# Finishing a unit's result within the next unit, in a routed feed-forward kernel

## What was changed

The six finishing operations, the copy of the token numbers and the addition of `keep` leave their place behind the multiplication with `prob` and stand in `finish_previous`, called in the next unit behind the split of its hidden rows, `total`, `lower` and `prob`, and ahead of `normalise`. It always works on 4 blocks of 128 rows; for a half unit the token numbers of the unused blocks are set out of range. A call behind the last unit finishes that one. GpSimd's scatter (`send_previous`) shifts by a unit likewise, and the split of an expert's next weights now waits for the second products of the expert before. The first call finds a zero result with no tokens. `nobody` and the unused `h_at` move `hhi` and `hlo` to other places in SBUF.

```diff
--- before.py
+++ after.py
@@ -970,10 +970,12 @@
     keep = sb("keep", [P, KEEP, SUB, D], F32)
     blank = t["blank"]
     token = sb("u_token", [P, SUB], I32)
+    nobody = sb("nobody", [P, SUB], I32)
     hn = sb("hn", [P, SUB, D], F32)
     xhi = sb("xhi", [P, KD, UNIT], F32R)
     xlo = sb("xlo", [P, KD, UNIT], F32R)
     hm = sb("hm", [P, KF, UNIT], F32)
+    sb("h_at", [P, 16], F32)
     hhi = sb("hhi", [P, KF, UNIT], F32R)
     hlo = sb("hlo", [P, KF, UNIT], F32R)
     ex = sb("ex", [P, SUB, E], F32)
@@ -1016,8 +1018,9 @@
     kept = sem("u_kept")
     scales_ready = sem("scales_ready")
     step = sem("u_step")
-    SEED = dict(y_clear=1, kept=1, prob_ready=1, hid_ready=KF, y_read=1, y_ready=KEEP,
-                split=2)
+    SEED = dict(y_clear=1, kept=1, prob_ready=1, hid_ready=KF, y_read=1, y_ready=KEEP - 1,
+                split=2, step=1)
+    NOBODY = 1 << 20
 
     w1_at = lambda w, b, k, f: w[:, b, k * F + f * P:k * F + (f + 1) * P]
     w2_at = lambda w, b, f: w[:, b, WF + f * D:WF + (f + 1) * D]
@@ -1135,10 +1138,25 @@
                 gather(first)
             load_weights(1)
 
+            def send_previous(u, subs):
+
+                pool.wait_ge(y_ready, u + 1 + SEED["y_ready"])
+                pool.nop(nofuse=True)
+                for s in range(subs):
+                    pool.indirect_dma_start(
+                        out=out[:, :], out_offset=bass.IndirectOffsetOnAxis(ap=token[:, s:s + 1], axis=0),
+                        in_=yo[:, s, :], in_offset=None, bounds_check=N - 1, oob_is_err=False,
+                    ).then_inc(y_sent, 16 * SUB // subs)
+                pool.wait_ge(y_sent, 16 * SUB * (u + 1))
+                pool.nop(nofuse=True)
+
             def expert(e, buf, begin, end):
 
 
                 if not (isinstance(e, int) and e == E - 1):
+                    if not (isinstance(e, int) and e == 0):
+                        pool.wait_ge(second_done, begin)
+                        pool.nop(nofuse=True)
                     split_weights(e + 1, 1 - buf)
                 if not (isinstance(e, int) and e >= E - 2):
                     pool.wait_ge(split, 2 * (e + 2))
@@ -1147,20 +1165,13 @@
 
                 def unit(u, subs):
                     gather(u + LEAD)
-                    pool.wait_ge(y_ready, u + 1 + SEED["y_ready"])
-                    pool.nop(nofuse=True)
-                    for s in range(subs):
-                        pool.indirect_dma_start(
-                            out=out[:, :], out_offset=bass.IndirectOffsetOnAxis(ap=token[:, s:s + 1], axis=0),
-                            in_=yo[:, s, :], in_offset=None, bounds_check=N - 1, oob_is_err=False,
-                        ).then_inc(y_sent, 16 * SUB // subs)
-                    pool.wait_ge(y_sent, 16 * SUB * (u + 1))
-                    pool.nop(nofuse=True)
+                    send_previous(u, SUB)
                     pool.sem_inc(y_clear, 1)
 
                 units(pool, e, begin, end, unit)
             experts(pool, expert)
             last_unit = pool.value_load(first_unit[0:1, E:E + 1], min_val=E, max_val=E * (UMAX + 1))
+            send_previous(last_unit, SUB // 2)
             pool.wait_ge(gathered, 16 * SUB * (last_unit + LEAD))
             pool.nop(nofuse=True)
 
@@ -1172,7 +1183,7 @@
 
                 act.wait_ge(gathered, 16 * SUB * (u + 1))
                 if not isinstance(u, int):
-                    act.wait_ge(y_ready, u + (1 - KEEP + SEED["y_ready"]))
+                    act.wait_ge(y_ready, u + (2 - KEEP + SEED["y_ready"]))
                     act.nop(nofuse=True)
                 act.activation(own[:, u % KEEP], rec[:], ACT.Copy)
                 act.activation(keep[:, u % KEEP], x1[:], ACT.Copy).then_inc(kept, 1)
@@ -1238,6 +1249,25 @@
                 v.wait_ge(xhi_ready, u + 1)
                 v.tensor_tensor(xlo[:], ps_T[:], xhi[:].bitcast(F32), ALU.subtract).then_inc(x_ready, 1)
 
+            def finish_previous(u, c, subs):
+
+                used = slice(0, subs)
+                old = (u + (KEEP - 1)) % KEEP
+                v.wait_ge(step, u * PER + SEED["step"])
+                v.tensor_scalar(finite[:, used], y[:, used], 0.0, 0.0, ALU.mult, ALU.is_equal)
+                v.tensor_scalar(low[:, used], y[:, used], 0.0, -HUGE, ALU.is_lt, ALU.mult).then_inc(step, c.inc())
+
+                v.wait_ge(y_clear, u + SEED["y_clear"])
+                v.tensor_copy(token[:], own[:, old, :, TOKEN].bitcast(I32))
+                v.tensor_scalar(yo[:, used], y[:, used], 0.0, HUGE, ALU.is_gt, ALU.mult).then_inc(step, c.inc())
+                v.wait_ge(step, c.now())
+                v.tensor_tensor(yo[:, used], yo[:, used], low[:, used], ALU.add).then_inc(step, c.inc())
+                v.wait_ge(step, c.now())
+                v.nop(nofuse=True)
+                v.copy_predicated(yo[:, used], finite[:, used], y[:, used]).then_inc(step, c.inc())
+                v.wait_ge(step, c.now())
+                v.tensor_tensor(yo[:, used], yo[:, used], keep[:, old, used], ALU.add).then_inc(y_ready, 1)
+
             def expert(e, buf, begin, end):
                 v.tensor_copy(b2e[:], b2b[:, bass.ds(e, 1), :].rearrange("p o d -> p (o d)")).then_inc(b2_own, 1)
                 v.wait_ge(b2_own, e + 1)
@@ -1245,7 +1275,7 @@
 
                 def unit(u, subs):
                     cols = slice(0, subs * P)
-                    c = Count(u * PER)
+                    c = Count(u * PER + SEED["step"])
                     for f in range(KF):
                         v.wait_ge(hhi_ready, KF * u + (f + 1))
                         v.tensor_tensor(hlo[:, f, cols], hm[:, f, cols], hhi[:, f, cols].bitcast(F32), ALU.subtract)\
@@ -1254,43 +1284,38 @@
                     v.wait_ge(ex_ready, u + 1)
                     v.tensor_reduce(total[:], ex[:], AX.X, ALU.add).then_inc(step, c.inc())
                     lower(u + 1)
-                    normalise(u + 2)
                     v.wait_ge(step, c.now())
                     v.reciprocal(prob[:], total[:]).then_inc(prob_ready, 1)
+                    finish_previous(u, c, SUB)
+                    normalise(u + 2)
 
                     v.wait_ge(second_done, u + 1)
-                    used = slice(0, subs)
                     for s in range(subs):
                         last = v.tensor_tensor(y[:, s, :], ps_Y[:, s, 0:D], b2e[:], ALU.add)
                     last.then_inc(y_read, 1)
+
+                    if subs < SUB:
+                        v.tensor_copy(own[:, u % KEEP, subs:SUB, TOKEN].bitcast(I32), nobody[:, subs:SUB])
                     v.wait_ge(prob_ready, u + 1 + SEED["prob_ready"])
                     v.wait_ge(y_read, u + 1 + SEED["y_read"])
                     for s in range(subs):
                         last = v.tensor_scalar(y[:, s, :], y[:, s, :], prob[:, s:s + 1], None, ALU.mult)
                     last.then_inc(step, c.inc())
-                    v.wait_ge(step, c.now())
-
-                    v.tensor_scalar(finite[:, used], y[:, used], 0.0, 0.0, ALU.mult, ALU.is_equal)
-                    v.tensor_scalar(low[:, used], y[:, used], 0.0, -HUGE, ALU.is_lt, ALU.mult).then_inc(step, c.inc())
-
-                    v.wait_ge(y_clear, u + SEED["y_clear"])
-                    v.tensor_copy(token[:], own[:, u % KEEP, :, TOKEN].bitcast(I32))
-                    v.tensor_scalar(yo[:, used], y[:, used], 0.0, HUGE, ALU.is_gt, ALU.mult).then_inc(step, c.inc())
-                    v.wait_ge(step, c.now())
-                    v.tensor_tensor(yo[:, used], yo[:, used], low[:, used], ALU.add).then_inc(step, c.inc())
-                    v.wait_ge(step, c.now())
-                    v.nop(nofuse=True)
-                    v.copy_predicated(yo[:, used], finite[:, used], y[:, used]).then_inc(step, c.inc())
-                    v.wait_ge(step, c.now())
-                    v.tensor_tensor(yo[:, used], yo[:, used], keep[:, u % KEEP, used], ALU.add).then_inc(y_ready, 1)
                     assert c.n == PER, c.n
 
                 units(v, e, begin, end, unit)
+            v.memset(y[:], 0.0)
+            v.memset(keep[:, KEEP - 1], 0.0)
+            v.memset(nobody[:], NOBODY)
+            v.memset(own[:, KEEP - 1, :, TOKEN:TOKEN + 1].bitcast(I32), NOBODY).then_inc(step, SEED["step"])
             normalise(0)
             lower(0)
             normalise(1)
             v.wait_ge(b2_loaded, 16)
             experts(v, expert)
+            last_unit = v.value_load(first_unit[0:1, E:E + 1], min_val=E, max_val=E * (UMAX + 1))
+            c = Count(last_unit * PER + SEED["step"])
+            finish_previous(last_unit, c, SUB // 2)
 
         @block.tensor
         def _(pe):
```

## The program it belongs to

```python
N, D, F, E = 50000, 256, 1024, 8
x = x + gnn(layernorm(x))                      # gather, weigh, add up by source
h = layernorm(x)
probs = softmax(h @ gate_w + gate_b)           # (N, E)
idx = argmax(probs); prb = probs[idx]
pos = place of the token among those of its expert
kept = pos < C                                 # C = ceil(1.25 * N / E)
hmid = relu(buf @ w1[e] + b1[e])               # buf: tokens of expert e
ybuf = hmid @ w2[e] + b2[e]
y = ybuf[idx, pos] * (prb * kept)
y = nan_to_num(y, nan=0.0, posinf=10000.0, neginf=-10000.0)
x = x + y                                      # float32 throughout
```

## Baseline

| what | value |
|---|---|
| time, median of 3 runs (lowest to highest) | 3386.58 us (3382.61 to 3402.73) |
| the profiled execution: time, span | 3379.09 us, 3377.5 us |
| busy: PE, DVE, ACT, POOL | 2864.8, 2206.2, 1635.7, 1879.1 us |
| 1350 to 3377.5 us, the expert phase's main part: PE busy | 1992.23 of 2027 us |
| granted TensorE clock there | 1.00 (0.91 in the last 77 us) |
| blocks of `hm` computed | 736, 8 to a unit: 92 units |
| scatters of 128 rows | 348, 4 to a unit and 2 to a half unit |

### One profiled run, no edit

How to read it: one execution, slowest core, us unless ns; L and a number is a source line. 1 busy time by engine, 2 the same in 40 slices (tenths; PEclk the granted TensorE clock), 3 DMA queues, 4 the chain that set the end, 5 groups by cost and what they waited for, 6 DMA issues and landing times.

```text
span 3377.5 us, 63438 instructions
## 1 busy us (share of the span) xinstructions
PE 2864.8 (85%) x19982; PEld 2609.5 (77%) x19983; DVE 2206.2 (65%) x5548; ACT 1635.7 (48%) x2924; POOL 1879.1 (56%) x1680
## 2 busy tenths in 40 slices
PE   5623433379999957999999999999999999999998
PEld 4523333269999956989889988989899899898987
DVE  7743534367877735677776766677766776767766
ACT  3321212146655624555655555555555555655554
POOL 6788888747777765436354334536434454335333
PEclk8766666656756658999999999999999999999999
DMA  9544444377776712112111111212111121111111
GB/s 379 152 73 76 74 79 83 46 274 238 271 243 236 262 41 89 51 39 72 39 60 59 45 44 46 69 35 70 47 48 45 42 69 49 43 43 47 41 46 45
DMA packets 182242, 321.97 MB, mean 95 GB/s; under 512 B 97649, under 2 KB 124348, under 8 KB 166256
## 3 DMA queue, kind: packets, MB, share of 16 engines
q0 software_dynamic: 89696, 146.98, 16.7%
q1 hardware_dynamic: 92432, 173.71, 15.4%
HBM read 186.52 MB, written 138.79 MB: 96 GB/s over the span
## 4 chain that ended last, share of the span: by engine, by line
PE 58%; DVE 2%; issue 1%; DMA 0%; POOL 0%; DVEq 0%; SPq 0%; ACT 0%; ACTq 0%; POOLq 0%
PE u_Y L1336 29%; PE u_H L1322 27%; PE u_T L1304 2%; DVE y L1269 0%; DVE y L1264 0%; DVE yo L1283 0%; DVE yo L1280 0%; DVE low L1274 0%; DVE yo L1278 0%; POOL u_x L1128 0%; DMA u_x<-out_x,u_rec 0%; DVE hlo L1251 0%; DMA u_rec<-slots 0%; DVEq L1250 0%; POOL out_x L1153 0%
## 5 line engine op out<-in xcount | busy, mean ns | idle before, releaser
L1153 POOL DMA_INDIRECT out_x<-yo,u_token x348 | 434.9, 1250 | 764.3 <-DVE yo L1285 667.5
L1336 PE MATMUL u_Y<-whi,hhi 128*128 128x256 f32 x2784 | 788.9, 283 | 16.1 <-DVE hlo L1251 15.8
L1201 ACT ACTIVATE hm<-u_H,b1e 128x512 f32<-128x512 f32 (+1 forms) x736 | 489.1, 665 | 632.4 <-PE u_H L1322 606.8
L1336 PE MATMUL u_Y<-wlo,hhi 128*128 128x256 f32 x2784 | 780.4, 280 | 0.0
L1336 PE MATMUL u_Y<-whi,hlo 128*128 128x256 f32 x2784 | 779.6, 280 | 0.0
L1128 POOL DMA_INDIRECT u_x<-out_x,u_rec x380 | 395.5, 1041 | 366.9 <-issue 329.5
L1322 PE MATMUL u_H<-xhi,whi 128*128 128x512 f32 (+1 forms) x1472 | 571.2, 388 | 17.1 <-issue 17.1
L1322 PE MATMUL u_H<-xlo,whi 128*128 128x512 f32 (+1 forms) x1472 | 564.4, 383 | 0.0
L1322 PE MATMUL u_H<-xhi,wlo 128*128 128x512 f32 (+1 forms) x1472 | 564.2, 383 | 0.0
L1336 PEld LDWEIGHTS u_Y<-whi,hhi 128*128 128x128 f32 x2784 | 526.4, 189 | 18.5 <-DVE hlo L1251 18.4
L1336 PEld LDWEIGHTS u_Y<-wlo,hhi 128*128 128x128 f32 x2784 | 526.6, 189 | 0.0
(11 more groups left out here) (149 smaller groups left out, 4746.0 us busy)
## 6 DMA issues: line engine op xcount, KB each, us to landing
x<-in_x SPq DMA_DIRECT2D x49, 1024.0 KB
out_x<-x SPq DMA_DIRECT2D x49, 1024.0 KB, 5.0
agg<-zeros SPq DMA_DIRECT2D x25, 1024.0 KB, 21.5
at<-agg SPq DMA_DIRECT2D x49, 512.0 KB, 5.9
raw<-in_L_ffn_w POOLq DMA_DIRECT2D x14, 1024.0 KB, 6.7
src_row<-in_src SPq DMA_DIRECT2D x25, 512.0 KB, 4.8
slots<-rec,slot_i POOLq DMA_INDIRECT x392
u_x<-out_x,u_rec POOLq DMA_INDIRECT x380
```

The costliest lines, as they stand in the source:

```text
L1153: pool.indirect_dma_start(out=out[:, :], out_offset=bass.IndirectOffsetOnAxis(ap=token[:, s:s + 1], axis=0), in_=yo[:, s, :], in_offset=No ...
L1201: act.activation(hm[:, f, cols], ps_H[:, f % 2, cols], ACT.Relu, bias=b1e[:, f:f + 1])\
L1336: last = pe.matmul(ps_Y[:, s, 0:D], a[:, f, rows], w2_at(w, buf, f), start=(f == 0 and j == 0), stop=(f == KF - 1 and j == 2))
```

## A guess before measuring

In the expert stage TensorE was taken never to wait in a whole unit, so only waits at the step to half units could go. Sum: 3386.6 - 15.8 + 4 + 0.5, about 3375 us, range 3364 to 3390.

## Measured

The edit saved 0.89% of the run time.

The changed kernel takes 3352.3 us (median of 11 runs, 3341.8 to 3371.93) against 3384.86 us (3369.62 to 3404.28) of the kernel before: ratio 0.9911, 95% interval 0.9884 to 0.9938. The gain is small, but clear of the noise. The forecast was 3375 us, range 3364 to 3390.

The account below looks back on a forecast made before the run.

Parts of the forecast that it names:

- the one that put the new places at nothing: Expert stage: TensorE's two phases both take 11.20 us, VectorE idling only in the second, so new hhi and hlo places bring nothing.
- TensorE's eight waits for `hlo`: Half unit behind a whole one: second products wait for the split behind the finishing; all eight, 15.8 us, should go.
- strongest way to the other side: Late finishing delays GpSimd's stores, then gathers and VectorE's reads: 2 us at each of 8 experts, 4 at end; about 3406 us.
- 4 us more at the end: At the very end VectorE reads y some 4 us late after a half unit, and it shows: 4 us at most.
- 15.8 - 4.5 = 11 us: Whole program: 15.8 us of waits gone, less 4 us at the end and 0.5 us between two half units.

## Afterwards

### Why the prediction was wrong

The step that failed is the one that put the new places at nothing. The change also moves the split operands `xhi`, `xlo`, `hhi` and `hlo` to other places in SBUF. The prediction said that both phases of a whole unit, the 48 first products and the 96 second products, take 11.20 us although VectorE idles in the second alone, and that the new places would therefore bring nothing. **They bring three quarters of the gain (0.68% of 0.89%), and are the main cause of the measured outcome.** With nothing changed but those places, the old order of work took 3361.1 us, ratio 0.9932 (0.9911 to 0.9953), and its whole unit fell from 23.27 to 22.89 us, as in the changed kernel. With only the order of work changed, at the old places, the time was 3377.99 us, ratio 0.9972 (0.9950 to 0.9993). The reading behind the step was correct, the conclusion was not: an equal time with VectorE busy or idle says at most that VectorE's accesses don't set it. It says nothing of what may depend on the places of TensorE's own operands, which are the same in every unit, so that the time looks like a property of the product.

What the places do, in us for the 48 first products (`xhi`, `xlo` streamed, weights loaded) and the 96 second products (weights streamed, `hhi`, `hlo` loaded) of a whole unit; stages are worked out from one profile each, and the last column is how long TensorE's granted clock was at 0.50 in the stage:

| start of xhi, hhi, mod 128 bytes | order of work | first | second | expert stage | of it at clock 0.50 |
|---|---|---|---|---|---|
| 96, 96 | old | 11.20 | 11.20, few 11.32 | 2071.0 | 13.7 |
| 96, 64 | old | 11.20 | 10.91 | 2050.2 | 27.3 |
| 0, 32 | old | 10.89 and 10.93 | 11.36 | 2060.5 | 10.2 |
| 0, 64 | old | 10.91 | 10.90 and 11.31 | 2041.6 | 13.7 |
| 96, 96 | new | 11.20 | 11.20 and 11.32 | 2061.6 | 3.4 |
| 0, 0 | new | 10.91 | 11.51 | 2058.8 | 3.4 |
| 0, 64 | new (the change) | 10.91 | 10.90 and 11.31 | 2037.3 | 17.1 |

First products follow the place of `xhi`, in both orders of work. Second products follow mostly that of `hhi`, and in part that of `xhi`; between the extremes, 10.91 and 11.51, lie 82 x 0.6 = 49 us of the kernel. TensorE's 19982 instructions are the same throughout. What the places change in the hardware stays open; no run here looked into it, nor were other distances than these tried. The unused tiles move other tiles too (`hn` and `hm` with `xhi`, those from `ex` to `yo` with `hhi`), and no run moved an operand of TensorE without them. That accesses of other engines set the rate is unlikely all the same: with `hhi` and `hlo` moved, the products of a whole unit start 113 or 114 ns apart almost from end to end, beside VectorE's work as in the last 6.4 us, in which VectorE waits. Nor do the runs say which part of a place counts, the residue that the table uses or the distance to another operand.

TensorE's eight waits for `hlo`, 15.8 us in all, each in the half unit behind a whole one, were to vanish. That step was right in mechanism: none is left there, and with the sum with the bias and the product with `prob` alone ahead of the split, the half unit's second products start without one. But the prediction booked them as gained, and the changed kernel has 12.8 us of such waits elsewhere.

These resemble what the prediction had named as its strongest way to the other side, a late finishing that delays GpSimd's stores beside the weight split; but it saw the harm in delayed gathers and took it to outweigh the gain, at 2 us for each of 8 experts on top of waits that stay. GpSimd splits the next weights for 19 us at an expert's start, ahead of the gather and the stores of its first unit. In the old order VectorE needed the cleared `yo` again only after its next second products; now the finishing is late in the unit and has 0.6 to 1.0 us of VectorE's idle time behind it, where there were 6.7. So VectorE stood for up to 10.1 us ahead of the token copy, and `y`, the next `hlo` and TensorE fell behind with it. With seven of the eight pieces of the later weight splits left out, the 12.8 us fell to 0.4 and the time to 3338.76 us (0.9880 of the kernel before, 0.9839 to 0.9922, the changed kernel being at 0.9911). That edit also takes away the slowing of VectorE beside the split, so the two shares aren't separated.

The prediction's 4 us more at the end was too small: it became 7.3 us, 21.7 for 14.4 from the start of the last product on. VectorE read the last `y` some 4.4 us after TensorE's end, as forecast, since it was still finishing the unit before. What was missed is that the last result's finishing then had to wait for the stores of the unit before it. The chain of waits of the changed kernel shows them, landing, and then VectorE:

```profile
3343.91 1.02 POOL out_x L1146
...
3348.01 2.42 DMA out_x<-yo,u_token
3350.52 0.15 DVEq L1261
...
3350.81 0.41 DVE yo L1262
```

For the new order of work alone the forecast was 15.8 - 4.5 = 11 us; at the old places it gave 0.28% of the 3386.52 us that the kernel before took alongside, some 9 us (2 to 17 by the interval). So this forecast came near, but by luck: neither the new waits nor the waiting stores were in it. Nor does the profile bear the terms out. At the old places the stage is 9.4 us shorter, of which 6.9 are waits for `hlo` (8.9 for 15.8) and some 5 the clock: TensorE's granted clock was at 0.50 for 3.4 us of the stage, before for 13.7, and such a stretch costs nearly half its length. Second products of 11.32 us take back a part. The end takes the rest, some 7 us. The range failed because of the places alone: they brought some 25 us, which the sum had at nothing.

### What to carry to other kernels

Where TensorE is always busy, a product's time is itself a thing to question: compare it over kernels that differ by the place of an operand, and take an edit that only adds a tile to SBUF as a possible change of the rate until the time of one product says otherwise. When two things change at once, run each alone: here schedule and places multiply (0.9932 x 0.9972), and the one that looked like bookkeeping gave the larger part.

Before work is put off into a later gap, follow the single buffer that it fills: the gap must hold not only the work but the slowest turn of the engine that empties the buffer, here 19 us of weight split ahead of the stores, and at the program's end nothing hides it.

### What the runs showed of the hardware

A product of 512 columns took, on the mean of a whole unit, 11.20 / 48 = 233 ns or 10.91 / 48 = 227 ns at a granted clock of 1.00 (2.4 GHz), one of 256 columns 11.51 / 96 = 120, 117 or 10.91 / 96 = 114 ns, by the place of its operands in SBUF; at a granted clock of 0.50 (1.2 GHz) one of 256 columns took 213 ns. The Trainium skill, page "TensorE: Matmul & The Clock Gate", section "Back-to-back issue gap", has for an isolated product N / 2.4 + 2.5 ns; for 512 and 256 columns that would be 216 and 109 ns, an estimate by that page. None of the products here comes down to it: the best are some 11 and 4 ns above, the measured times decide, and part of the distance moves with the place.

The rate of second products isn't set by their own operands alone. With `xhi` and `hhi` both moved, second products take 10.90 us in one unit and 11.31 in the next, without a difference in the program's loop; with `xhi` at its old place they take 10.91 in each. Why isn't shown.

In the expert stage TensorE's granted clock fell to 0.50 only beside its own waits. The stages of the eight profiled kernels have 25 such stretches, and each begins within 1.5 us of the end of a wait for `hlo` of some 2 us. Not every such wait has one: in the kernel before it is four of eight. With the waits all but gone (0.4 us) the clock stayed at 1.00 through the whole stage.

VectorE and GpSimd slow each other at the weight split. The four `hn` operations took 5.25 us beside it and 1.38 us elsewhere. GpSimd's eight casts at the same split took 9.02 us in the changed kernel, where more of VectorE's work runs beside them, and 5.44 us before. The Trainium skill, page "GPSIMD Engine Reference", section "Specifications", says that GpSimd shares its SBUF interfaces with VectorE and that they contend when VectorE's instruction is in a 2-port mode or has two SBUF inputs. The 5.25 us of `hn` beside the split agree in kind; in which mode `hn` runs, no row shows.
